# Moving one tile's transposes a quarter step forward in a top-32 attention and expert kernel, with routing operands padded to 128 rows

**Profiler page.** One profiled execution on the slowest core, in us unless ns is written; L12 is line 12 of the kernel. 1 busy time (PEld: TensorE's weight loads), 2 busy tenths in 40 slices (PEclk: granted clock), 3 DMA queues, 4 the chain that ended last, 5 costly groups with the idle time before them and its releaser, 6 DMA issues. The chain is left out here.

```text
span 251.6 us, 5549 instructions; the slowest of 8 cores (245.1 to 251.6 us)
## 1 busy us (share of the span) xinstructions
PE 235.7 (94%) x1634; PEld 201.3 (80%) x1634; DVE 215.1 (86%) x867; ACT 164.1 (65%) x515; POOL 129.4 (51%) x257
## 2 busy tenths in 40 slices
PE   8998999889699999999999999999989999997996
PEld 7986787768587887787887887779968899996894
DVE  3799999999999999999999999998899993003683
ACT  2457778857559886867859788658444848553560
POOL 5606999732217681537816768727027636457000
PEclk9999999999999999999999999999985579999999
DMA  5790000000000000000000000000000000000000
GB/s 145 172 292 17 3 0 4 0 4 1 0 3 1 3 0 1 3 0 1 0 4 12 3 1 3 0 0 1 3 0 12 4 0 0 3 0 1 13 0 10
DMA packets 3635, 4.53 MB, mean 18 GB/s; under 512 B 643, under 2 KB 3213, under 8 KB 3606
## 3 DMA queue, kind: packets, MB, share of 16 engines
q1 hardware_dynamic: 3174, 3.87, 5.8%
q10 hardware_dynamic: 432, 0.31, 0.4%
HBM read 3.92 MB, written 0.26 MB: 17 GB/s over the span
## 5 line engine op out<-in xcount | busy, mean ns | idle before, releaser
L551 DVE MATCH_REPLACE8 WORK<-TOPV,WORK 128x48 f32<-128x48 f32 (+29 forms) x180 | 76.3, 430 | 0.0
L543 DVE MAX8 TOPV<-WORK 128x8 f32<-128x48 f32 (+29 forms) x180 | 70.6, 434 | 0.0
L1049 PE MATMUL pO<-VX,PT 128*128 128x128 f32 x320 | 48.9, 285 | 0.9 <-ACT PT L813 0.3
L1006 PE MATMUL pS<-KT,QB 128*128 128x128 f32 (+24 forms) x116 | 39.9, 425 | 5.5 <-ACT S L778 4.3
L1049 PEld LDWEIGHTS pO<-VX,PT 128*128 128x128 f32 x320 | 42.6, 199 | 2.3 <-ACT PT L813 2.0
L470 POOL TENSOR_TENSOR fu<-fa,fc 128x128 f32<-128x128 f32 x39 | 17.8, 456 | 42.4 <-ACT fc L880 30.4
L1037 PE MATMUL pT<-minus_ident,WORK 128*128 128x128 f32 x244 | 36.5, 281 | 0.2
L813 ACT ACTIVATE PT<-pT 128x128 f32<-128x128 f32 (+3 forms) x64 | 27.8, 434 | 12.7 <-PE pT L1037 12.3
L1037 PEld LDWEIGHTS pT<-minus_ident,WORK 128*128 128x128 f32 x244 | 32.2, 197 | 1.0 <-ACT WORK L805 1.0
L778 ACT ACTIVATE S<-pS 128x80 f32<-128x80 f32 (+29 forms) x58 | 23.3, 401 | 11.5 <-PE pS L1007 11.4
L796 ACT ACTIVATE E<-S,NMAX 128x16 f32<-128x16 f32 (+31 forms) x64 | 29.5, 508 | 1.0
(11 more groups left out here) (172 smaller groups left out, 462.5 us busy)
## 6 DMA issues: line engine op xcount, KB each, us to landing
w_w<-in_w SPq DMA_DIRECT2D x3, 832.0 KB
w_wmod_cols<-in_wmod_cols ACTq DMA_DIRECT2D x2, 128.0 KB, 3.3
xres<-in_x SPq DMA_DIRECT2D x4, 64.0 KB, 2.8
out<-osum SPq DMA_DIRECT2D x4, 64.0 KB, 1.6
xin<-in_x SPq DMA_DIRECT2D x1, 192.0 KB, 4.5
w_wmod_rows<-in_wmod_rows SPq DMA_DIRECT2D x1, 128.0 KB
xin<-in_x SPq DMA_DIRECT2D x1, 64.0 KB, 2.0
w_ident<-in_ident SPq DMA_DIRECT2D x1, 64.0 KB, 2.5
```

The lines of the kernel that those rows point to most:

```text
L543: dve.max(TOPV[:, slot, k, 8 * r:8 * r + 8], src[:, slot, k, 0:n]).then_inc(s["search"], 1)
L551: dve.match_replace(out=WORK[:, slot, k, 0:n], in_to_replace=TOPV[:, slot, k, 8 * r:8 * r + 8], in_values=src[:, slot, k, 0:n], imm_value= ...
L1006: pe.matmul(bank[:, 0:wide], QB[:, j, :, :], KT[:, g, 0:wide], start=True, stop=False)
L1049: ins = pe.matmul(pO[:, VW * k:VW * k + VW], PT[:, H % 2, P * c:P * c + P], VX[:, c, k % NG, :], start=c == 0, stop=c == blocks - 1)
```

**Starting point.**

| what | value |
|---|---|
| time, median of 3 runs | 255.09 us (251.89 to 255.25) |
| the profiled execution's own time | 253.37 us |
| span of the slowest core (core 3), its mean granted TensorE clock | 251.6 us, 0.966 |
| span of core 5, its mean granted clock | 245.1 us, 0.998 |
| busy on core 3: PE, PEld, DVE, ACT, POOL | 94%, 80%, 86%, 65%, 51% |
| VectorE idle between the end of the search and `rsum` L720, core 3 and core 5 | 17.4 us, 10.8 us |
| granted clock of core 3, 170 to 200 us and 200 to 212 us | 0.79, 0.82 |
| granted clock of core 5 in the same stretches | 1.00, 1.00 |

**Reference program.**

```python
mod = (_silu(c) @ wmod).reshape(8, 6, 1, -1)          # sa, ca, ga, sb, cb, gb; ga and gb kept away from 0
h = _layernorm(x) * (1 + ca) + sa
q, k, v = (h @ W.T + b for each of q, k, v)           # 16 heads of 8
scores = where(causal, -inf, q k^T / sqrt(8))
attn = softmax(only the 32 largest scores of each row)
x = x + ga * ((attn v) @ Wo.T + bo)
h = _layernorm(x) * (1 + cb) + sb
s = softmax(h @ gate_w.T); idx = top_2(s + gate_b); rw = s at idx, else 0
up = silu((h @ w1 + b1) * (h @ w3 + b3))              # 8 experts of 176 hidden, and the shared one
x = x + gb * (sum_e rw_e * (up_e @ w2_e + b2_e) + shared(h))
```

**Change tried.** In the pair-searched steps (5 to 15) the first tile of a step is transposed in the last quarter of that same step, and the other three tiles each a quarter sooner in the following step; its value products and the normalisation of the outputs move with them. The tile that GpSimd subtracts is now tile 3 in place of tile 0, and none in the last step. The transposes that gather the last chunk's outputs are split: steps 12 and 13 at quarter 1 of step 15, step 14 at its quarter 3, and only step 15 after the search; one buffer of outputs (`osb`) grows from 4 to 8 steps for that. The routing weights, their transpose, `sel` and `b2_gb` are padded with zeros from 9 to 128 rows, filled by three memsets on GpSimd, and the load of the late weights waits for them.

```diff
--- before.py
+++ after.py
@@ -40,6 +40,7 @@
 LAST = STEPS - 1
 DEEP = 3
 AHEAD = DEEP - 1
+HELD = 8
 
 
 def tile_of(s, k):
@@ -65,12 +66,12 @@
     return PAIR if s >= FIRST_PAIRED else TILES
 
 
-POOL_KEEPS = 1
+KEPT = (3,)
 
 
 def pool_keeps(s, k):
 
-    return together(s) == PAIR and k < POOL_KEEPS
+    return together(s) == PAIR and s < LAST and k in KEPT
 
 
 def kept_count(s, k):
@@ -102,17 +103,28 @@
 
 SLOTS = FT + 3
 SLOTS_IN = {7: (0, 0, 0, 2), 8: (1, 1, 1, 1), 9: (1, 0, 0, 0), 10: (1, 1, 2, 1), 11: (1, 1, 1, 3), 12: (1, 2, 2, 1), 13: (1, 4, 0, 1), 14: (1, 0, 1, 4), 15: (2, 2, 0, 1)}
-SLOTS_LATE = (2, 0, 1, 1, 0, 1, 0, 2)
+SLOTS_LATE = (2, 1, 1, 0, 1, 0, 2)
 
 
 KEEP_BUSY = {('c', 0): 6, ('x', 0): 1, ('h', 0): 3, ('k', 0): 2, ('hidden', 2): 5, ('norm', 2): 8, ('hidden', 1): 4, ('hidden', 0): 4, ('hidden', 3): 3, ('out', 3): 2, ('norm', 3): 3, ('route', 0): 5, ('rows', 0): 3, ('route', 1): 3, ('rows', 1): 3, ('t', 0): 3, ('t1', 0): 2, ('t2', 0): 2, ('s3', 0): 1, ('s5', 0): 1, ('s9', 0): 2, ('s10', 0): 2, ('s11', 0): 2, ('scores', 13): 1, ('scores', 14): 1, ('scores', 15): 1, ('scores', 16): 1, ('scores', 17): 1, ('scores', 18): 1, ('scores', 19): 1, ('scores', 20): 1, ('scores', 21): 1, ('scores', 22): 1, ('scores', 23): 1, ('scores', 24): 1, ('scores', 25): 1, ('scores', 26): 1, ('scores', 27): 1}
 
 
-CHUNK_WORK = {(5, 2): ('project', 0), (6, 0): ('root', 0), (6, 3): ('norm', 0), (7, 0): ('router', 0), (9, 1): ('project', 1), (9, 3): ('root', 1), (10, 1): ('norm', 1), (10, 3): ('router', 1), (13, 1): ('project', 2), (13, 2): ('root', 2), (14, 0): ('norm', 2), (14, 1): ('router', 2)}
+CHUNK_WORK = {(5, 2): (('project', 0),), (6, 0): (('root', 0),), (6, 3): (('norm', 0),), (7, 0): (('router', 0),), (9, 1): (('project', 1),), (9, 3): (('root', 1),), (10, 1): (('norm', 1),), (10, 3): (('router', 1),), (13, 1): (('project', 2),), (13, 2): (('root', 2),), (14, 0): (('norm', 2),), (14, 1): (('router', 2),), (15, 1): (('gather', 12), ('gather', 13)), (15, 3): (('gather', 14),)}
 
 BESIDE = {1: ((4, 'inputs', 0),), 6: ((22, 'norm', 0),), 7: ((4, 'scale', 0), (19, 'logits', 0), (30, 'route', 0)), 9: ((29, 'norm', 1),), 10: ((8, 'scale', 1),), 11: ((0, 'logits', 1), (17, 'route', 1)), 12: ((9, 'finish', 0),), 14: ((0, 'norm', 2), (9, 'scale', 2), (13, 'logits', 2), (16, 'route', 2), (29, 'finish', 1))}
 
 
+SLOTS_FIRST = ()
+
+
+def probs_at(st, k):
+
+    if together(max(st - 1, 0)) == TILES:
+        first = [(st - 1, k)] if st else []
+        return first + ([(st, 0)] if together(st) == PAIR and k == TILES - 1 else [])
+    return [(st - 1, k + 1) if k < TILES - 1 else (st, 0)]
+
+
 def pieces(st):
 
 
@@ -120,29 +132,33 @@
 
 
     if st < STEPS:
+        for k in range(PAIR, TILES):
+            if st and pool_keeps(st - 1, k):
+                yield "keep", TILES * (st - 1) + k
         for k in range(TILES):
             if st + AHEAD < STEPS:
                 yield "score", TILES * (st + AHEAD) + k
-            if st:
-                yield "probs", TILES * (st - 1) + k
-            if k == 0 and st > 1:
-                yield "outputs", st - 2
+            if (st, k) in SLOTS_FIRST:
+                for _ in range(SLOTS_IN[st][k] if st in SLOTS_IN else 0):
+                    yield "slot", st
+            for x, i in probs_at(st, k):
+                yield "probs", TILES * x + i
             if k == 0 or (k == 1 and together(st) == TILES) or (k == 2 and together(st) == PAIR):
                 yield "exp", PAIRS * st + (k > 0)
             if k == 2 and together(st) == PAIR:
                 yield "rest", PAIRS * st
-            for _ in range(SLOTS_IN[st][k] if st in SLOTS_IN else 0):
-                yield "slot", st
-            if k >= PAIR and pool_keeps(st, k - PAIR):
-                yield "keep", TILES * st + k - PAIR
-            if (st, k) in CHUNK_WORK:
-                yield CHUNK_WORK[st, k]
-        if st:
-            yield "values", st - 1
+            if (st, k) not in SLOTS_FIRST:
+                for _ in range(SLOTS_IN[st][k] if st in SLOTS_IN else 0):
+                    yield "slot", st
+            if (st - 1, TILES - 1) in probs_at(st, k):
+                yield "values", st - 1
+                yield "outputs", st - 1
+            for piece in CHUNK_WORK.get((st, k), ()):
+                yield piece
         if st == LAST:
-            yield "probs", TILES * LAST
-            yield "outputs", LAST - 1
-            yield "probs", TILES * LAST + 1
+            for k in range(PAIR):
+                if (LAST, k) not in probs_at(LAST, TILES - 1):
+                    yield "probs", TILES * LAST + k
             for k in range(PAIR, TILES):
                 yield "exps", TILES * LAST + k
         if searched(st) and together(st) == TILES:
@@ -150,7 +166,7 @@
         if searched(st):
             yield "rest", PAIRS * st + 1
     else:
-        after_search = (("probs", TILES * LAST + 2), ("probs", TILES * LAST + 3), ("gather", FINAL), ("values", LAST),
+        after_search = (("probs", TILES * LAST + 2), ("probs", TILES * LAST + 3), ("values", LAST),
                         ("project", FINAL), ("root", FINAL), ("norm", FINAL), ("router", FINAL))
         for i, piece in enumerate(after_search):
             yield piece
@@ -201,7 +217,7 @@
             return ctx.enter_context(nc.psum_tensor(name, shape, F32))
 
 
-        W = {name: sb("w_" + name, list(ap.shape)) for name, ap in w_d.items()}
+        W = {name: sb("w_" + name, [P if name == "sel" else ap.shape[0], ap.shape[1]]) for name, ap in w_d.items()}
 
         def col(name, i=0, n=None):
             at = COL_AT[name] + i
@@ -227,7 +243,7 @@
         woT_ga = sb("woT_ga", [P, D])
         ga_bo = sb("ga_bo", [P, D])
         w2_gb = sb("w2_gb", [P, FT, D])
-        b2_gb = sb("b2_gb", [E + 1, D])
+        b2_gb = sb("b2_gb", [P, D])
 
         xin = sb("xin", [P, NQ, D])
         xres = sb("xres", [P, NC_, D])
@@ -254,7 +270,7 @@
         ORAW = sb("ORAW", [P, 2, TILES, OW])
         rsum = sb("rsum", [P, 2, TILES])
         rown = sb("rown", [P, TILES, QH])
-        osb = sb("osb", [P, 4, TILES, QH, DH])
+        osb = sb("osb", [P, HELD, TILES, QH, DH])
         OT = sb("OT", [P, P])
 
         x2 = sb("x2", [P, NC_, D])
@@ -273,8 +289,8 @@
         ridx = sb("ridx", [P, 8], U32)
         ridf = sb("ridf", [P, 2])
         rhit = sb("rhit", [P, 2, E])
-        rw = sb("rw", [P, E + 1])
-        rwT = sb("rwT", [E + 1, 2, P])
+        rw = sb("rw", [P, P])
+        rwT = sb("rwT", [P, 2, P])
 
         fa = sb("fa", [P, 2, P])
         fc = sb("fc", [P, 2, P])
@@ -297,7 +313,7 @@
         MID, OTP = M[:, 0:P], M[:, P:3 * P]
 
         names = """x_first x_rest xres_loaded w_cols w_mod_1 w_mod_2 w_ident w_first w_second w_late stored
-            consts ones warmed  c_tanh c_silu mod_step wide mod_full mod_done rows_full rows_done gate_step gates_ready
+            consts ones padded warmed  c_tanh c_silu mod_step wide mod_full mod_done rows_full rows_done gate_step gates_ready
             wo_ready w2_ready xres_ready
             stat1 rstd1 rstd2 ln1 xT_full hT_done k_full q_full v_full keys_zeroed k_evac q_evac v_evac qb_first qb_rest zeroed
             scores scopied search nmax e1_done e2_done p_done  pt_full pt_evac pv_done o_evac rsum_done rown_done
@@ -317,7 +333,7 @@
             return d[a:a + w, :]
 
         def load(eng, name, sem):
-            eng.dma_start(W[name][:, :], w_d[name]).then_inc(s[sem], 16)
+            eng.dma_start(W[name][0:w_d[name].shape[0], :], w_d[name]).then_inc(s[sem], 16)
 
 
         @block.sync
@@ -331,6 +347,7 @@
                 load(sp, name, "w_second")
             for c in range(NC_):
                 sp.dma_start(xres[0:CHUNKS[c][1], c, :], tokens(x_d, c)).then_inc(s["xres_loaded"], 16)
+            sp.wait_ge(s["padded"], 3)
             for name in late_names:
                 load(sp, name, "w_late")
             for c in range(NC_):
@@ -354,7 +371,7 @@
                                      col("own").unsqueeze(1).to_broadcast([P, TILES, QH]), ALU.mult)
 
         def own_outputs(eng, st):
-            return eng.tensor_tensor(osb[:, st % 4, :, :, :],
+            return eng.tensor_tensor(osb[:, st % HELD, :, :, :],
                                      ORAW[:, st % 2, :, 0:QH * DH].rearrange("p k (e d) -> p k e d", e=QH),
                                      rown[:, :, :].unsqueeze(3).to_broadcast([P, TILES, QH, DH]), ALU.mult)
 
@@ -401,6 +418,9 @@
             pool.memset(one_row[:, :], 1.0).then_inc(s["ones"], 1)
             pool.memset(VX[:, :, :, OW - 1:VW], 1.0).then_inc(s["ones"], 1)
             pool.memset(rw[:, E:E + 1], 1.0).then_inc(s["ones"], 1)
+            pool.memset(rw[:, E + 1:P], 0.0).then_inc(s["padded"], 1)
+            pool.memset(b2_gb[:, :], 0.0).then_inc(s["padded"], 1)
+            pool.memset(W["sel"][:, :], 0.0).then_inc(s["padded"], 1)
             pool.tensor_copy(bv_wide[:, :], col("bv").to_broadcast([P, P])).then_inc(s["wide"], 1)
```

(18 more changed lines are left out.)

**Estimate beforehand.** VectorE was taken to bound the kernel until the search ends, TensorE behind it. Queue 2.9 us plus tail 2.7 less memsets 0.3 made 5.3 us; with the clock's 2 or so, 7.6: 247.5 us, between 243 and 251.5.

**Outcome.** The kernel now needs 5.0% less time.

The kernel after takes 241.22 us (median of 4 runs, 240.41 to 242.14), the kernel before 255.09 us (251.89 to 255.25): a ratio of 0.9495, 95% interval 0.9397 to 0.9594.

A forecast was written before the change was run, and what follows sets the result against it.

The forecast's parts named there:

- The price of a 9-row operand: In expert slots behind the search: each visit to 9-row operands costs about 0.4 us; three slots give back 1.2 us.
- The search should still end near 210 us: Up to the search's end: VectorE hardly waits and gets no less to do, so the end stays near 210 us.
- The queue behind the search: TensorE's queue after the search: gathering 1.35 us, three slots 1.2, work moved ahead about 0.3; together 2.9 us less.
- The tail: Final chain, nearly all on TensorE: six to seven 9-row visits and two bias products give about 2.7 us.
- The three memsets: At the start: they add some 1.9 us to GpSimd, mostly in idle time; 0.3 us is taken off the gain.
- The strongest way to be slower: Paired steps: GpSimd's subtraction and earlier transposes stall TensorE and ScalarE about 1 us in each of eleven; about 261 us; slower 0.05.
- The clock: Slowest core, which loses 6.5 us to it: the lighter queue of steps 14 and 15 absorbs a further 2 us or so.

**Why the prediction was wrong.**

**The main cause of the 13.9 us is that TensorE was behind inside the search, not only behind it, and that the 128-row routing operands take about 0.4 us off each expert slot.** With the padding alone the kernel took 244.15 us, 10.8 us less than the kernel before timed beside it (254.93). With the new order alone it took 253.55 us, no measurable difference. Where a core starts its search varies by some 2.5 us; counted from its first search of 128 keys to its end, core 5 took 219.8 us before, 214.1 with the padding alone, 219.6 with the new order alone and 211.5 after, all at full clock while it worked. So of 8.3 us the padding gives 5.7 by itself, and the new order 2.6 on top of it.

That TensorE's time in the queue is what acts, three kernels in the new order show. Steps 7 to 13 hold 30 expert slots, 26 of them with a 9-row matmul. With both changes the search takes 180.8 us. By estimate, the 9-row form adds 9.9 us there (26 x 0.38), and the search took 184.7 us; two unread calls ahead of each slot, at 128 rows, add 13.5 us (30 x 0.45), and it took 188.1; four add 26.7 us (30 x 0.89), and it took 201.3. From the first of these to the second the search grew by 3.4 us for 3.6 us of work, and from the second to the third by 13.2 for 13.2. Once the room is used up, about 6 us by these numbers (9.9 less the 3.9 that the search grew), each further us on TensorE costs the search about one.

- *The price of a 9-row operand*, 0.4 us per visit read from the spacing of the matmuls, was right: a slot went from 1.27 to 0.89 us. The Trainium skill, TensorEngine Tiling (Array Packing), Key Properties, says that a change of tiling mode drains TensorE; the spacings agree with such a cost on the way in and on the way out, about 0.2 us each, though no run separates it from other causes.
- *"The search should still end near 210 us"* was the step that failed. On core 5 it ended at 206.7 us instead of 209.9, and took 180.8 us instead of 184.6. The prediction said that VectorE hardly waits and took nothing off the search, though the waits of the kernel before listed 3.3 us for the logits, two waits, the longest 2.0: that one lies in the search, where chunk 2's logits are taken. TensorE was busy 39.0 of the 40 us from 140 to 180 us and came late to the logits; after, it was busy 37.1 us and waited 0.50 us for the input of those logits. With the padding alone this wait is gone and the search 2.1 us shorter. Ahead of the logits TensorE also worked off 26 unread matmuls, 16 of them (1.8 us) while the input of the matmul behind them was ready. No run took them out, so what they cost stays open: ScalarE's copy of the logits' input came late too, at 176.00 us, behind that engine's own queue.
- *A VectorE instruction beside GpSimd's subtraction.* A further 0.8 us was an 8-column instruction of 1.02 us instead of 0.21; it ended at 184.38 us, where GpSimd's subtraction of the first tile ended at 184.36. The padded kernel in the old order has three stretched instructions: a normalisation of 0.73 us instead of 0.33, beside GpSimd's scaling of the outputs, and two small ones of 0.78 and 0.81 us instead of 0.15 and 0.21, beside a subtraction. The kernel after has none of the three; together 1.6 us, that fits the 1.7 us that its search gains on the padded one. This is read from the traces and not shown by an experiment: the subtraction was moved only together with the rest of the order. The Trainium skill, SBUF — State Buffer, "A bandwidth-pool intuition that's wrong (but worth ruling out)", says that GpSimd and a VectorE operation that uses both ports cannot run at once; the common end agrees with one waiting for the other, which instruction holds the port here no run shows.
- *The queue behind the search*, forecast as 2.9 us less, gave 2.5 (10.80 to 8.31 us). The gathering moved into step 15 is about 1.0 of it: put back, the wait was 9.36 us.
- *The tail*, forecast as 2.7 us less, gave 2.0 (22.16 to 20.12 us). The term was over-sized: the first group of eight sel matmuls kept its 1.15 us (1.16 after), three of the five shorter groups gave 0.4 us each with what is behind them, and the last two only 0.13 and 0.19 us. The tail with padding alone was 20.0 us.
- *The three memsets* were charged with 0.3 us. The first 128-key search starts at 25.2 to 27.5 us on the eight cores before and at 25.2 to 27.6 us after, so nothing that can be told from that spread.
- *The strongest way to be slower*, stalls of about 1 us in each paired step from the earlier transposes, did not happen. But the queue does react to the order: the order alone moves a tile ahead of chunk 2's norm and logits, and with TensorE full this costs what it gains.
- *The clock* was under-sized. In 12 executions of the kernel before, cores at a clock of 0.995 or more span 246.8 us on average and the slowest core 252.5 us: 5.7 us. In the four of the kernel after it is 237.5 and 239.1 us: 1.6 us. So of the 13.4 us of the slowest core, 9.3 are there at full clock (1 us more than the 8.3 above, a count that leaves out where a core starts) and 4.1 went with the clock. The prediction gave it "2 us or so"; its sum of 7.6 us takes 2.3, as the rest is 5.3.

What brings the clock down is not fully settled. The records show the fall to half speed at 187 to 190 us on three of eight cores of the kernel before, just behind 0.86 and 0.36 us of idle time and among 9-row slots; the other five had the same idle time and slots and did not fall there. The kernel with the padding alone had 1.20 and 0.37 us of idle time at the same place and no core fell before its end. With the idle time filled and 9 rows kept, three cores fell at 192 to 194 us for 3.4 us. With 128 rows and four unread calls ahead of each slot none fell in the profile, though three of its 32 core records show 0.994. So both the 9-row form and the idle time seem to have a part, and an overfull TensorE did not bring the long stretches; but the kernel after, with 128 rows and 1.21 and 0.37 us of idle time, still fell for 3.4 us on two cores. The cause stays open. The Trainium skill, TensorE: Matmul & The Clock Gate, Part 1, says that the gate follows how busy TensorE has been and knows two levels, and that a third one, 13/16, holds once three cores of a die run dense matmuls. The stretches here stand at 0.50 and 1.00, and in the run with four unread calls ahead of each slot, with all eight cores busy 30.00 of 30.00 us, the clock was 1.00 and no 13/16 was seen; the measurement decides.

**What to carry to other kernels.**

An engine that is never late on average can still hold up the bottleneck at one place: read each wait of the bottleneck engine with its time, and not only the total. When a second engine is busy nearly all of a stage (39.0 of 40 us here), a saving in each of its small pieces is worth more than its share on the last chain, since it comes back as fewer waits further up; and a reordering that gains nothing by itself can pay once there is room (here 2.6 us on top of the padding, nothing measurable without it). Small matmuls whose contraction is a few rows can be worth padding to the shape of their neighbours, as here.

**What the runs showed of the hardware.**

- A visit to 9-row float32 operands between 128-row ones costs 0.38 us (a slot of 1.27 us became 0.89), about 0.2 us each way, though a 9-row weight load itself takes no longer (0.18 us against 0.19).
- One float32 call of 128 columns is two matmuls on TensorE and 0.22 us; eight such matmuls in a row take 0.89 us. An experiment that adds such calls must be sized by that, and one here was not.
- A core lost about 6 us of span to one stretch of 17 us at half speed, and different cores fall in different executions of one program: 15 of 96 core records of the kernel before had a mean clock under 0.97, with a mean span of 252.9 us. The metric, the slowest core, took such a core in 10 of the 12 executions of which these are the records.
